# LN3's normalised rows made by GpSimd instead of VectorE

**Profile.** One profiled execution on the slowest core, in us unless ns is written; L12 is line 12 of the kernel. 1 busy time (PEld: TensorE's weight loads), 2 busy tenths in 40 slices (PEclk: granted clock), 3 DMA queues, 4 the chain that ended last, 5 costly groups with the idle time before them and its releaser, 6 DMA issues.

```text
span 1663.0 us, 22108 instructions; the slowest of 8 cores (1630.0 to 1663.0 us)
## 1 busy us (share of the span) xinstructions
PE 1309.8 (79%) x8736; PEld 817.5 (49%) x8736; DVE 834.9 (50%) x923; ACT 248.1 (15%) x345; POOL 61.7 (4%) x117
## 2 busy tenths in 40 slices
PE   1127997795696696874997588866699889999999
PEld 1124876574475575753875244433344334444444
DVE  2444343333451442522656555666657786777651
ACT  4553010010010010000100156665000000000000
POOL 2000000000010000000000000000000000000000
PEclk9977999798798798987998779987899989999999
DMA  9997999799799799799778523544365866575761
GB/s 240 253 263 166 189 217 220 180 214 220 209 214 185 214 213 228 176 233 223 203 232 272 183 102 153 203 165 167 108 219 177 279 232 235 193 254 212 240 202 51
DMA packets 86053, 338.45 MB, mean 204 GB/s; under 512 B 10112, under 2 KB 23312, under 8 KB 58304
## 3 DMA queue, kind: packets, MB, share of 16 engines
q1 hardware_dynamic: 49536, 207.64, 38.7%
q0 software_dynamic: 13376, 77.88, 27.2%
q10 hardware_dynamic: 23040, 51.52, 8.0%
HBM read 353.57 MB, written 51.51 MB: 244 GB/s over the span
## 4 chain that ended last, share of the span: by engine, by line
DMA 36%; PE 35%; DVE 14%; ACT 7%; issue 6%; another core or an unknown queue 1%; SPq 1%; DVEq 0%; ACTq 0%; POOL 0%; POOLq 0%
DMA qring<-qw 21%; PE psb L627 9%; PE psb L516 7%; DVE qring L702 7%; DMA xpc<-xn 5%; DVE wring L723 5%; DMA xrow<-xp 5%; PE psg L627 4%; PE ptr L627 4%; PE psg L572 4%; DMA w1t<-w 2%; ACT scrap L992 2%; PE psb L597 2%; PE psg L552 1%
## 5 line engine op out<-in xcount | busy, mean ns | idle before, releaser
L702 DVE TENSOR_TENSOR qring<-qring,s_sb 128x2048 f32<-128x2048 int32 x128 | 292.7, 2287 | 285.8 <-DMA qring<-qw 237.5
L516 PE MATMUL psb<-wring,hT 128*128 128x256 bf16 x3584 | 421.2, 280 | 16.7 <-DVE wring L723 16.7
L516 PEld LDWEIGHTS psb<-wring,hT 128*128 128x128 bf16 x3584 | 353.9, 100 | 81.2 <-issue 32.4
L723 DVE TENSOR_TENSOR wring<-qring,z_sb 128x2048 bf16<-128x2048 f32 x128 | 293.4, 2292 | 28.8 <-DVE qring L702 19.5
L627 PE MATMUL psb<-wring,hT 128*128 128x512 bf16 x1024 | 238.2, 388 | 12.1 <-DVE wring L723 12.1
L572 PE MATMUL psg<-w2t,w1t 128*128 128x400 bf16 (+4 forms) x1408 | 186.2, 295 | 36.1 <-DMA w1t<-w 36.1
L498 PE MATMUL ptr<-ident_bf,hrow 128*128 128x128 bf16 x768 | 68.1, 252 | 133.3 <-DVE hT L779 96.4
L572 PEld LDWEIGHTS psg<-w2t,w1t 128*128 128x128 bf16 x1408 | 127.9, 101 | 88.3 <-issue 42.9
L627 PEld LDWEIGHTS psb<-wring,hT 128*128 128x128 bf16 x1024 | 99.1, 99 | 138.9 <-issue 29.9
L956 ACT ACTIVATE junk<-xpc 128x512 bf16<-128x512 f32 x56 | 35.3, 630 | 725.9 <-DVE xpc L790 720.4
L498 PEld LDWEIGHTS ptr<-ident_bf,hrow 128*128 128x128 bf16 x768 | 57.2, 114 | 144.7 <-issue 143.4
(11 more groups left out here) (69 smaller groups left out, 598.6 us busy)
## 6 DMA issues: line engine op xcount, KB each, us to landing
qring<-qw SPq DMA_DIRECT2D x128, 1024.0 KB, 7.2
w1t<-w POOLq DMA_DIRECT2D x32, 1024.0 KB, 26.5
w2t<-w POOLq DMA_DIRECT2D x32, 1024.0 KB, 18.7
xrow<-xp SPq DMA_DIRECT2D x8, 2048.0 KB, 30.2
x_d<-row ACTq DMA_DIRECT2D x8, 2048.0 KB, 8.1
ypc<-x_d SPq DMA_DIRECT2D x64, 256.0 KB, 6.7
y_out<-ypc ACTq DMA_DIRECT2D x64, 256.0 KB, 6.7
xpc<-xn SPq DMA_DIRECT2D x56, 256.0 KB, 9.6
```

Source lines behind the costliest of these rows:

```text
L516: ins = t.matmul(psb[j // 2][:, o:o + 256], hTc(j, 8 * g + cc), w1ch(4 * h + g, cc), start=False, stop=(g == 3 and cc == 7 and j % 2 == 1))
L702: v.tensor_tensor(qf, qi, rows(s_sb), op=ALU.mult).then_inc(dq_mul, 1)
L723: v.tensor_tensor(w, qf, rows(z_sb), op=ALU.add).then_inc(dq, 1)
```

**Starting point.**

| what | value |
|---|---|
| median of 3 runs | 1735.73 us (1676.83 to 1753.54) |
| profiled execution's own time | 1664.77 us |
| its span, slowest core | 1663.0 us (cores 1630.0 to 1663.0) |
| TensorE matmul busy | 1309.8 us, 79% |
| VectorE busy | 834.9 us, 50% |
| ScalarE busy | 248.1 us, 15% |
| GpSimd busy | 61.7 us, 4% |
| chain that ended last | DMA 36%, TensorE 35%, VectorE 14%, ScalarE 7%, issue 6% |

**Task.**

```python
def _layernorm(x, axis=-1, eps=1e-5):
    m = jnp.mean(x, axis=axis, keepdims=True)
    v = jnp.var(x, axis=axis, keepdims=True)
    return (x - m) / jnp.sqrt(v + eps)
# attn: D x D, masked; ffn: int weights, 4096 x 32 groups x 128
attn = jnp.einsum('ds,td->st', w1, w2) * sparse_mask
y = jax.nn.gelu(jnp.einsum('bds,st->bdt', x, attn) + b2, approximate=False)
w = (qweight.astype(jnp.float32) * scales + scaled_zeros).reshape(O, I)
out = jnp.einsum('bsi,oi->bso', x, w) + bias
# layer
x = x + 0.5 * ffn(_layernorm(x))   # LN1, F1
x = x + attn(_layernorm(x))        # LN2, attention stage
x = x + 0.5 * ffn(_layernorm(x))   # LN3, F2
```

**Change tried.** LN3's subtraction and multiplication run on GpSimd, after its last DMA. VectorE still forms the mean and the reciprocal of the deviation and signals `ln_fac` behind the latter; GpSimd signals `ln_norm3`, on which the transposes, the row loads and the loads of F2's first x tiles wait. The instruction, its operands and its access patterns are the same; LN1 and LN2 stay on VectorE.

```diff
@@ row_load, y_load (sync)
-                        sync.wait_ge(ln_norm, LNS[3, j - 3] + 1)
+                        sync.wait_ge(ln_norm3, j - 2)
...
-                        sync.wait_ge(ln_norm, LNS[3, 5] + 1)
+                        sync.wait_ge(ln_norm3, 6)
@@ gpsimd
             g.dma_start(out=at_sb[:].rearrange("p (s t) -> p s t", t=396),
                         in_=at_d.rearrange("s p t -> p s t")[:, :, 0:396]).then_inc(at_ld, 16)
+            for j in range(NJ):
+                g.wait_ge(ln_fac, j + 1)
+                if j > 0:
+                    g.wait_ge(pe_tr, 4 * TRS[3, j - 1] + 4)
+
+                src = row[:, (j % 3) * D:(j % 3) * D + D].rearrange(
+                    "p (g c i) -> p c g i", g=32, c=32, i=4)
+                out = hrow[:, D:2 * D].rearrange("p (c g i) -> p c g i", c=32, g=32, i=4)
+                g.tensor_scalar(out, src, st_col(3, j, 0), st_col(3, j, 5),
+                                op0=ALU.subtract, op1=ALU.mult).then_inc(ln_norm3, 1)
@@ tensor: transposes
-                t.wait_ge(ln_norm, LNS[l, j] + 1)
+                if l == 3:
+                    t.wait_ge(ln_norm3, j + 1)
+                else:
+                    t.wait_ge(ln_norm, 8 * (l - 1) + j + 1)
@@ vector: ln_norm_row
                 v.wait_ge(ln_sqrt, LNS[l, j] + 1)
+                if l == 3:
+                    v.reciprocal(st_col(l, j, 5), st_col(l, j, 2)).then_inc(ln_fac, 1)
+                    return
                 chain(v.reciprocal(st_col(l, j, 5), st_col(l, j, 2)))
...
-                    out = hrow[:, (l - 2) * D:(l - 2) * D + D]
-                    if l == 3:
-
-                        src = src.rearrange("p (g c i) -> p c g i", g=32, c=32, i=4)
-                        out = out.rearrange("p (c g i) -> p c g i", c=32, g=32, i=4)
+                    out = hrow[:, 0:D]
```

More of the change, by code:

```diff
@@ L176, in build_nc @@
     ln_norm = sem1("ln_norm")
+    ln_fac = sem1("ln_fac")
+    ln_norm3 = sem1("ln_norm3")
     ac_st = sem1("ac_st")
@@ L760, in ln_norm_row @@
                 else:
-                    if l == 2 and j == 0:
+                    if j == 0:
                         v.wait_ge(pe_gen, 32)
-                    if j > 0:
+                    else:
                         v.wait_ge(pe_tr, 4 * TRS[l, j - 1] + 4)
                     src = row[:, (j % 3) * D:(j % 3) * D + D]
-                    out = hrow[:, (l - 2) * D:(l - 2) * D + D]
-                    if l == 3:
-                        src = src.rearrange("p (g c i) -> p c g i", g=32, c=32, i=4)
-                        out = out.rearrange("p (c g i) -> p c g i", c=32, g=32, i=4)
+                    out = hrow[:, 0:D]
                 v.tensor_scalar(out, src, st_col(l, j, 0), st_col(l, j, 5),
```

**Forecast.** The prediction took the attention rounds as bound by a loop of short steps, not one busy engine. Gains of 5 and 5 us against 16 us for late loads made 6 us slower: 1741 us, range 1670 to 1775 us.

**After the run.** Change in run time: +3.0%.

| | changed kernel | kernel before | ratio, 95% interval |
|---|---|---|---|
| first comparison | 1728.67 us median (1722.43 to 1735.48, 4 runs) | 1707.23 us median (1676.83 to 1753.54, 4 runs) | 1.0304, 1.0228 to 1.038 |
| same kernels again, later | 1731.67 us median (1727.21 to 1740.11, 4 runs) | 1666.91 us median (1656.8 to 1755.88, 13 runs) | 1.0406, 1.0369 to 1.0443 |

The change makes the kernel slower, by 3 to 4%. Some runs (those of the kernel before above 1.7 ms, and two of one experiment) fell into a slower state of one die: the ratios leave them out, so that the first one rests on two runs of the kernel before, and the medians keep them.

A forecast was written before the change was run, and what follows sets the result against it.

The forecast's parts named there:

- this later release of the row: Attention stage: loads of rows 3 to 7 wait for the normalised row three before; five loads cost 16 us.
- 2.4 us of slack: Row load's last part: issued at 1066.62, there at 1074.1 with median 7.5 us, taken by VectorE at 1076.50.
- the size of GpSimd's time: LN3's normalisation of a row on GpSimd: estimated 5 to 9 us; at 8 us the load is 5.6 us late.
- the clearly slower end: GpSimd needs some 16 us a row; five rounds add 55 us, less 10: 1780 us; over 2% slower, chance 0.20.
- the gain of up to 2.4 us behind each of the last two rows: VectorE, last two rows: a dequantisation follows at once, so up to 2.4 us each is freed, 5 us more.
- The gain that the prediction saw in a middle round: VectorE's first addition could start near 1064.8, not 1065.51: about 0.8 us in each of six rounds, 5 us.
- 6 us slower: Net for the whole kernel: 16 us cost minus 10 us gain, well under one per cent.

**Why the prediction was right in direction and wrong in size.**

The main cause: GpSimd needs 14.1 us for the instruction that VectorE does in 2.41 us, and the attention stage's round, the time from one row tile to the next, is a loop that passes through it: the load of the row three further on waits until the normalised row is made. The round went from 25.0 to 34.2 us. With only rows 0 to 5 on GpSimd the kernel still took 1.0301 times as long (1.0244 to 1.0357), and with GpSimd working as long but nothing waiting for it the round was back at 24.3 us and the ratio at 1.0058. The second cause: behind the last two rows, 6 and 7, VectorE's dequantisation and GpSimd hold each other up, 11.1 us each time; with only these two rows on GpSimd the ratio was 1.0119 (1.008 to 1.0158).

- The prediction named this later release of the row as the price, and said that the load has 2.4 us of slack. The wait was right: 14.1 - 2.4 = 11.7 us later, less 2.4 us of slack, is 9.3 us a round; measured 34.2 - 25.0 = 9.2 us. Over five rounds that is 46 us, and the attention stage, taken up to F2's second block of weights, grew by 46.4 us with rows 0 to 5 alone on GpSimd. That the size fits so closely is in part luck. The slack was worked out with 7.5 us to landing, the median of all parts of a load; the part issued last had a median of 8.4 us, which leaves 1.5 us. Against that, the rest of the round, from `evict_last` to the normalisation, became some 0.7 us shorter (11.1 to 10.4 us in the mean of five).
- The step that failed first is the size of GpSimd's time. It was estimated at 5 to 9 us and the sum taken at 8 us, from VectorE's rate for two tensors (4.6 us for 4096 elements) and a guess on its access pattern of short runs of four elements. No GpSimd arithmetic stood in the trace before. Measured, 14.1 us, and as much with one run of 4096 elements, so the runs of four were not the reason; what the reason is stays open. With 16 us the prediction itself had worked out five rounds of 11 us, the clearly slower end to which it gave a chance of 0.20; that is what happened.
- The step that failed second is the gain of up to 2.4 us behind each of the last two rows, where a dequantisation follows at once. It does start at once (0.17 us after the start of the reciprocal that releases GpSimd, 1184.91 against 1184.74 us), but runs against GpSimd: its second pass takes 13.38 us in place of 2.29 us. Instead of a gain of 5 us there was a loss of some 20 us: the stage with only these two rows on GpSimd grew by 19.7 us. The prediction did not ask what runs on VectorE beside GpSimd. The Trainium skill does (SBUF — State Buffer, "Who interferes with whom"): a VectorE instruction with two SBUF inputs contends with a GpSimd instruction that reads SBUF, one with a single SBUF input outside the two-port modes does not. The trace agrees on both: the dequantisation, two SBUF inputs, was held up; the additions to the row, which read PSUM and SBUF, kept their 0.69 us beside GpSimd.
- The gain that the prediction saw in a middle round, about 0.8 us because VectorE can start the additions earlier, was right: 0.7 us where nothing waits for GpSimd.
- That the transposes of the normalised row also wait for GpSimd was not said. By itself this path makes a round of 28.9 us: with the row loads no longer waiting for GpSimd the kernel still took 1.0244 times as long (1.019 to 1.0299). In the changed kernel it lies hidden under the longer path through the load.
- So the net was not 6 us slower but 3.0% by the first comparison and 4.1% by the second. As a difference, which is what the sum was about, the forecast was too small by a factor of about ten. That its time of 1741 us lies near the measured median of 1728.67 us is luck: it set out from 1735.73 us for the kernel before, some 70 us above the later median of 1666.91 us, and so its start was too high by about as much as its cost was too low.

**What to carry to other kernels.**

An idle engine is not a free one: before moving work to it, ask what waits for the result and what the work keeps occupied, and count its duration around the whole loop, for here 11.7 us more on GpSimd came back as 9.2 us in every round although VectorE was freed. Where no trace has the engine doing that operation, a price from another engine's rate is no bound; measure it alone first, since some 2 us of slack do not make up for 11.7 us. And look at what the relieved engine does next: here a pass with two operands in SBUF took 13.38 us in place of 2.29 us while GpSimd read there.

**What the runs showed of the hardware that was not expected.**

GpSimd's subtract-and-multiply on 128x4096, f32 to bf16, took 14.13 to 14.14 us on every core in the rows in which VectorE ran no dequantisation beside it: 3.45 ns per element of a partition, 5.9 times VectorE's 2.41 us, and the same for runs of 4 elements and for one run of 4096. The Trainium skill (GPSIMD Engine Reference, "4.1 Engine selection") calls GpSimd "roughly line-rate" for elementwise work with one input; the measurement decides, and no such rate was seen here. Whether the two arithmetic steps or the types cost the time was not tried.

Behind rows 6 and 7, where both read SBUF, the first to start kept its speed and the other waited: GpSimd lost 1.93 us to a VectorE pass of 2.29 us that had begun 0.23 us earlier, and the next VectorE pass lost 11.1 us to GpSimd. That pass, however, ended at 1200.76 us, 0.45 us before GpSimd's recorded end at 1201.21 us, though it needs 2.29 us by itself. The Trainium skill (SBUF — State Buffer, "SBUF: two separate sides") has the engine that comes second blocked for the whole instruction of the first; the ends on record do not quite show that, and spans on GpSimd are rough.

TensorE's granted clock fell with the longer rounds. The stretch from 1000 to 1100 us (its length, then the busy times of TensorE, its weight loads, VectorE, ScalarE and GpSimd, the granted clock, the DMA share and GB/s), for the kernel before, the changed kernel and the one in which nothing waits for GpSimd:

```profile
1000.00:1100.00 100.00, 82.97 (x670) 48.57 (x671) 60.00 (x145) 64.32 (x89) 0.00 (x0) 1.00 0.46 160
```

```profile
1000.00:1100.00 100.00, 72.48 (x479) 40.40 (x479) 36.97 (x102) 46.97 (x64) 40.57 (x4) 0.76 0.29 112
```

```profile
1000.00:1100.00 100.00, 84.64 (x690) 49.78 (x689) 52.28 (x144) 66.30 (x91) 58.33 (x5) 1.00 0.50 183
```

At 1.00 the clock is at the upper of its two levels, 2.4 GHz; the mean of 0.76 is a mixture with the lower one, 1.2 GHz, around waits such as the 6.5 us that TensorE stood idle until 1080.15 us for `evict_last` (from 1074 to 1085 us the granted clock was 0.50). The 32 matrix products behind that wait took 9.4 us in place of 7.1 us, but they are not in the chain of this stretch, so this is a consequence of the long rounds and not their cause.
